# A graph attention layer on one core: short float32 matmuls become three exact bf16 parts

## The chip, the cores and the metric

The kernel runs on one core of one Trainium2 chip. The metric is device time in microseconds (us), from the first to the last instruction with what lies around them, and the median over several runs of the same program. The core's engines work side by side and meet at semaphores: TensorE (PE, matmuls; PEld is its weight loading), VectorE (DVE), ScalarE (ACT), GpSimd (POOL, which here issues gathers from memory) and SyncE (SP, which issues the other transfers).

## What is computed

A network of two graph layers over 3125 nodes of 256 features. The edges are drawn at random, 25000 in both directions and one loop per node, 53125 in all, sorted by the node they go to. The first layer is two graph convolutions with layer norm ahead and a residual. The second, the one that matters here, is an attention layer with two sets of heads (4 of 64 and 8 of 32 features, which the kernel treats as 16 heads of 32):

```python
def _gat_conv(x, src, dst, W, a_src, a_dst, bias, heads, out_ch, n_nodes):
    h = (x @ W).reshape(n_nodes, heads, out_ch)
    alpha_s = jnp.einsum('nhc,hc->nh', h, a_src)
    alpha_d = jnp.einsum('nhc,hc->nh', h, a_dst)
    e = jax.nn.leaky_relu(alpha_s[src] + alpha_d[dst], negative_slope=0.2)
    m = jax.ops.segment_max(e, dst, num_segments=n_nodes)
    ex = jnp.exp(e - m[dst])
    denom = jax.ops.segment_sum(ex, dst, num_segments=n_nodes)
    a = ex / (denom[dst] + 1e-16)
    msg = h[src] * a[:, :, None]
    out = jax.ops.segment_sum(msg, dst, num_segments=n_nodes)
    return out.reshape(n_nodes, heads * out_ch) + bias
```

Its two outputs are joined, go through an ELU, a 512 x 256 projection and a residual.

## The kernel before, in words

The program has several stages (setup, two convolutions, attention). The change lies in the last one alone, which begins near 840 us of the profile. There the edges are worked in chunks of 18 tiles of 128 edges (2304), one chunk for each block of 125 nodes here, 25 in all. A chunk is handled as two halves of nine tiles.

GpSimd gathers, for each tile, the 128 rows of the table that the edges come from (512 features and 16 scores in float32) into `ring`, which has five slots of half a chunk (`pool_phase`, L1866: 18 gathers per chunk). It may write a slot when TensorE has signalled `f.used` for what stood there before, which the denominators do at the end of each half (L1690).

The edges' target nodes are held as one-hot rows: `hotb` (bf16, 128 wide, made by VectorE at L1458), its transpose `hotT` (TensorE L1640, copied out by ScalarE), and `hot`, a float32 copy 125 wide that ScalarE makes (L1755). A matmul with one-hot weights sums edges into nodes, one with the transposed rows spreads nodes' values over edges.

Every engine has a written-out program for one chunk, with the work of the chunks around it folded in: `gat_vector` (L1597), `gat_tensor` (L1705), `gat_scalar` (L1791). One lap of chunk k, for VectorE: multiply the first three, the next six, then the other nine tiles of rows by their attention weights (`weigh`, L1552); in between, copy the scores of chunk k+1 (L1470, waits for its gathers) and scan them for maxima along runs of edges (L1473); carry the maxima across partitions, through two small transposes on TensorE (L1481); finish the sums of the node block k-1 (`node_sums`, `node_rows`); finish the run maxima of k+1 (`whole_runs`, L1488 to L1492); make the one-hot rows of k+2; wait for the nodes' maxima from TensorE (L1510) and work them out (`node_maxima`), at its end as three bf16 parts of a float32 value (L1518 to L1521), wait for them spread over the edges (L1532), and form the weights' exponents (`edge_weights`); ScalarE takes the exponentials (L1777) and the next lap begins.

TensorE in the same lap: 18 sums of weighted rows (L1681, float32, 512 columns), the denominators of each half (L1688, float32, 16 columns), the maxima to nodes of k+1 (`to_nodes`, L1662, float32, 17 columns), the spreading to edges (`to_edges`, L1673, 54 bf16 matmuls of 32 columns), the transposes and projection of the block k-1 (L1695, L1702), and the transposes of one-hot rows (L1640). All waits of an engine are in the order of its program, so that what waits holds up all that is behind it.

A float32 matmul shows as two passes in the profile, each with a weight load of its own. `ch.step` (L68) issues an instruction on VectorE and waits for its end before the next one may read its result.

## Time and profile before

| | us |
|---|---|
| median of 3 runs | 1684.75 (1682.85 to 1689.37) |
| the profiled execution | 1697.18 |
| its span | 1695.7 |
| TensorE busy in it | 1467.2 |
| VectorE busy in it | 1115.2 |
| GpSimd busy in it | 828.8 |
| ScalarE busy in it | 493.4 |
| mean granted TensorE clock | 0.911 of full |

Busy times of different stages stand in one sum here; a stage's own figures come from windows of the trace. A row of the timeline gives the start and the time from the first start to the last end of one or several like instructions, and in brackets how long the engine stood idle ahead of them and who released it.

### The profile page before, as it was taken

The numbers are of one execution on the slowest core, as the hardware profiler recorded it, in microseconds if no ns is written. First come the engines' busy times: TensorE is split into PE (matmuls) and PEld (weight loads), VectorE is DVE, ScalarE is ACT, GpSimd is POOL, SyncE is SP. The second block draws the span as 40 slices with busy tenths as digits, with TensorE's granted clock in tenths as the row PEclk, the third lists the DMA queues.
The fourth block names the chain that finished last, engine by engine and source line by source line (L and its number), as shares of the span: only waits on it lengthen the run. The fifth ranks groups of instructions, "written<-read, shape, count | busy, mean of one in ns | idle before, by whom it ended". The sixth has DMA issues, their size and how long they took to land.

```text
span 1695.7 us, 34899 instructions
## 1 busy us (share of the span) xinstructions
PE 1467.2 (87%) x11390; PEld 1069.0 (63%) x11390; DVE 1115.2 (66%) x2421; ACT 493.4 (29%) x1338; POOL 828.8 (49%) x1241
## 2 busy tenths in 40 slices
PE   3907999999947999996079999999999998999897
PEld 2705888888836888884056556566565665666564
DVE  8758867777723666664057766776767677668764
ACT  1523344333320111111113323322432333233231
POOL 1023221111115655553576786766758678666810
PEclk9957999999978999998569998988979999889998
DMA  7001222222453545443764565656656656665621
GB/s 162 2 4 41 75 75 75 93 76 73 133 142 83 148 149 145 149 145 100 212 177 135 160 199 160 177 144 179 173 139 183 179 168 177 175 173 153 188 79 37
DMA packets 113542, 222.03 MB, mean 131 GB/s; under 512 B 45690, under 2 KB 69179, under 8 KB 113258
## 3 DMA queue, kind: packets, MB, share of 16 engines
q0 software_dynamic: 39712, 127.12, 27.0%
q1 hardware_dynamic: 73712, 93.41, 19.3%
q8 instruction: 65, 1.06, 0.3%
q14 instruction: 53, 0.43, 0.1%
HBM read 176.00 MB, written 44.90 MB: 130 GB/s over the span
## 4 chain that ended last, share of the span: by engine, by line
PE 23%; issue 10%; DVE 9%; POOL 5%; DMA 3%; ACT 2%; SPq 0%; DVEq 0%; POOLq 0%; ACTq 0%
PE bank L1681 12%; POOL ring L1866 5%; PE bank L1662 5%; DVE ring L1552 4%; PE bank L1688 3%; DMA ring<-table,idx 2%; PE bank L1673 1%; DVE pre L1473 1%; PE bank L1695 1%; PE bank L1702 1%; ACT neg L1784 1%; DVE ash L1470 0%; DVE car L1481 0%; ACT pos L1787 0%; ACT ex L1777 0%
## 5 line engine op out<-in xcount | busy, mean ns | idle before, releaser
L1866 POOL DMA_INDIRECT ring<-table,idx x450 | 571.3, 1270 | 242.7 <-issue 136.8
L1681 PE MATMUL bank<-ring,hot 128*125 128x512 f32 x900 | 482.7, 659 | 6.0 <-DVE ring L1552 3.2
L1552 DVE TENSOR_TENSOR ring<-ring,ex 128x1536 f32<-128x1536 f32 (+2 forms) x75 | 249.6, 3356 | 19.6 <-ACT ex L1777 11.7
L848 PE MATMUL bank<-g_one,adj 125*128 125x257 bf16 x1875 | 248.9, 275 | 0.0
L1681 PEld LDWEIGHTS bank<-ring,hot 128*125 128x125 f32 x900 | 165.1, 204 | 125.6 <-issue 119.8
L848 PE MATMUL bank<-g_two,adj 125*128 125x257 bf16 x1875 | 218.6, 274 | 20.0 <-DMA g_two<-parts_d 20.0
L848 PEld LDWEIGHTS bank<-g_two,adj 125*128 125x128 bf16 x1875 | 184.4, 99 | 46.1 <-issue 20.4
L848 PEld LDWEIGHTS bank<-g_one,adj 125*128 125x128 bf16 x1875 | 173.5, 98 | 20.2
L1662 PEld LDWEIGHTS bank<-fl,hot 128*125 128x125 f32 x900 | 127.2, 214 | 46.5 <-issue 46.5
L1784 ACT ACTIVATE neg<-bank,nabT 128x125 f32<-128x125 f32 x100 | 28.2, 366 | 419.0 <-PE bank L1695 419.0
L905 POOL CAST src_v<-src_w 128x18 f32<-128x18 int32 x29 | 11.8, 406 | 252.5 <-DMA cut<-steps_d 252.5
L1662 PE MATMUL bank<-fl,hot 128*125 128x17 f32 x900 | 118.4, 273 | 1.9 <-DVE fl L1492 1.9
L1688 PEld LDWEIGHTS bank<-ex,hot 128*125 128x125 f32 x900 | 105.2, 190 | 13.0 <-issue 13.0
L828 ACT CAST adj<-bank 128x504 bf16<-128x504 f32 (+1 forms) x182 | 96.3, 536 | 49.1 <-PE bank L815 32.1
L1688 PE MATMUL bank<-ex,hot 128*125 128x16 f32 x900 | 104.0, 258 | 0.0
L1510 DVE TENSOR_SCALAR hp<-bank 125x1 f32<-125x1 f32 x25 | 4.0, 159 | 137.7 <-PE bank L1662 137.7
L946 DVE SCALAR_TENSOR_TENSOR acc_b<-acc_b,goes,bank 128x257 f32<-128x257 f32 x50 | 24.2, 483 | 105.5 <-PE bank L848 105.5
L1748 ACT COPY hotT<-bank 128x768 bf16<-128x768 bf16 x75 | 59.9, 798 | 98.9 <-PE bank L1640 98.9
L815 PE MATMUL bank<-oh_d,oh_q 128*128 128x126 bf16 x650 | 66.7, 220 | 12.6 <-ACT adj L828 11.0
L1771 ACT ACTIVATE xs<-self_h,ab 125x32 f32<-125x32 f32 (+1 forms) x300 | 69.2, 356 | 0.0
L1640 PEld LDWEIGHTS bank<-iden_b,hotb 128*128 128x128 bf16 x450 | 30.6, 104 | 58.7 <-issue 25.3
L815 PEld LDWEIGHTS bank<-oh_d,oh_q 128*128 128x128 bf16 x650 | 50.6, 99 | 21.7 <-ACT adj L828 11.9
(294 smaller groups left out, 2119.3 us busy)
## 6 DMA issues: line engine op xcount, KB each, us to landing
adj_d<-adj SPq DMA_DIRECT2D x26, 800.0 KB, 4.3
adj<-adj_d SPq DMA_DIRECT2D x26, 800.0 KB, 4.6
self_h<-table SPq DMA_DIRECT2D x29, 257.8 KB
ring<-table,idx POOLq DMA_INDIRECT x450, 3.9
table<-row SPq DMA_DIRECT2D x25, 257.8 KB
flags_d<-oh_k POOLq DMA_DIRECT2D x29, 172.0 KB, 4.3
rec_f<-flags_d SPq DMA_DIRECT2D x29, 172.0 KB
parts_d<-stage SPq DMA_DIRECT2D x25, 188.0 KB
```

Of the source, the lines that this page charges most:

```text
L815: last = pe.matmul(group_bank(k, g)[:, i * DW:(i + 1) * DW], oh_q[:, k.slot(1, 2), s], oh_d[:, k.slot(1, 2), s], start=True, stop=True)
L828: act.copy(adj[:, k.slot(1, 2), GROUPS[g][0]:GROUPS[g][0] + m, 0:DW], group_bank(k, g)[:, 0:m * DW].rearrange("p (i n) -> p i n", i=m)).th ...
L848: last = pe.matmul(bank[:, 0:w], tile[0:BP, k.slot(0, 2), s], G[g][:, s, lo:lo + w], start=(s == 0 and i == 0), stop=(s == NS - 1 and i == 2))
L1552: dve.tensor_tensor(v, v, w, ALU.mult).then_inc(s_ms, 1)
L1640: last = pe.transpose(pb4b[:, (j % 6) * P:(j % 6 + 1) * P], hotb[:, (2 * u + g) % SLOTS, j % HALF], iden_b[:])
L1662: last = pe.matmul(pb[5][0:BP, 400:401 + HEADS], hot[:, (2 * u + j // HALF) % SLOTS, j % HALF], fl[:, j], start=(j == 0), stop=(j == TILES ...
L1681: pe.matmul(pb[NUMB[u]][0:BP, :], hot[:, q, j], ring[:, q, j * ROW3:j * ROW3 + 2 * D], start=a, stop=z)
L1688: last = pe.matmul(pb[3][0:BP, 0:HEADS], hot[:, (2 * u + g) % SLOTS, j], ex[:, u, g * HALF + j], start=(g == 0 and j == 0), stop=(g == 1 a ...
L1748: act.copy(hotT[:, 6 * m:6 * m + 6], pb4b[:, 0:6 * P].rearrange("p (j n) -> p j n", j=6)).then_inc(s_oc, 1)
L1771: last = act.activation(xs[0:BP, lo:lo + w], self_h[0:BP, u, lo:lo + w], ACT.Copy, scale=ab5[0:BP, u, 1, lo // HW:lo // HW + 1])
L1784: last = act.activation(neg[:, c], x_c, ACT.Relu, bias=nabT[:, c:c + 1], scale=-1.0)
L1866: pool.indirect_dma_start(ring[:, q % SLOTS, j * ROW3:(j + 1) * ROW3], None, table3, bass.IndirectOffsetOnAxis(idx[:, u, t:t + 1], 0)).the ...
```

## The change

The 18 maxima matmuls and both denominators take bf16 one-hot weights (`hotb`, 128 wide) in place of float32 ones (`hot`, 125 wide). A float32 value is given to them as three bf16 parts: the upper 16 bits of the float32 word are read in place, as a bf16 array with a step of two (`high`); VectorE subtracts that part from the value, and from the rest its upper half again. The maxima are 54 matmuls of 17 columns (three parts one after the other into the same sums), the denominators 18 of 48 columns (three parts side by side, added when they are read, by a reduction). The parts to the edges, until now cast to bf16 and subtracted, are made in the same way. The 54 maxima matmuls stand in one piece after two sums of the second half, where three pieces of six stood after two, three and four. Some working tiles are laid over older tensors (`acc`, `xo`, `xs`), and the exponentials have three buffers in place of five.

```diff
+    def mark(self, ins):
+        self.n += 1
+        ins.then_inc(self.sem, 1)
+        return self.n
+
+    def need(self, n):
+        self.eng.wait_ge(self.sem, self.base + n)
...
+def high(ap):
+
+    return ap.bitcast(BF16)[..., 1::2]
...
-            fl = sc("fl", [P, TILES, HEADS + 1])
+            fl = sc("fl", [P, TILES, 3, HEADS + 1])
...
-            ex = sc("ex", [P, UNROLL, TILES, HEADS])
-            xs = sc("xs", [P, 2 * D])
+            ex = sc("ex", [P, 3, TILES, 3, HEADS])
+            xs = wg[:, 1].rearrange("p i n -> p (i n)")
...
-                dve.tensor_copy(fl[:, :, HEADS], rec_f[:, u, LASTF])
-                dve.tensor_tensor(fl[:, :, 0:HEADS].rearrange("p j h -> p h j"), pre[:],
-                                  rec_f[:, u, LASTF].unsqueeze(1).to_broadcast([P, HEADS, TILES]), ALU.mult).then_inc(s_fl, 1)
+                dve.tensor_copy(fl[:, :, 0, HEADS], rec_f[:, u, LASTF])
+                whole = ch.mark(dve.tensor_tensor(fl[:, :, 0, 0:HEADS].rearrange("p j h -> p h j"), pre[:],
+                                                  rec_f[:, u, LASTF].unsqueeze(1).to_broadcast([P, HEADS, TILES]),
+                                                  ALU.mult))
+                if before is not None:
+                    sum_ready = rows_added(dve, ch, *before)
+                ch.need(whole)
+                rest = ch.mark(dve.tensor_tensor(fl[:, :, 1], fl[:, :, 0], high(fl[:, :, 0]), ALU.subtract))
+                if before is not None:
+                    inverse = rows_inverse(dve, ch, sum_ready)
+                ch.need(rest)
+                dve.tensor_tensor(fl[:, :, 2], fl[:, :, 1], high(fl[:, :, 1]), ALU.subtract).then_inc(s_fl, 1)
+                if before is not None:
+                    rows_divided(dve, ch, inverse)
...
-                t = tmp[b, 0:2 * HEADS]
-                ch.step(dve.tensor_copy(rb[b, 0], rr[b]))
-                ch.step(dve.tensor_tensor(t, rr[b], rb[b, 0], ALU.subtract))
-                ch.step(dve.tensor_copy(rb[b, 1], t))
-                dve.tensor_tensor(rb[b, 2], t, rb[b, 1], ALU.subtract).then_inc(s_r3, 1)
+                ch.step(dve.tensor_tensor(rr[b, 1], rr[b, 0], high(rr[b, 0]), ALU.subtract))
+                dve.tensor_tensor(rr[b, 2], rr[b, 1], high(rr[b, 1]), ALU.subtract).then_inc(s_r3, 1)
...
                     dve.tensor_tensor(v, v, w, ALU.mult).then_inc(s_ms, 1)
+                    x3 = ex[:, NUMB[u]]
+                    if g == 0 and a == 0:
+                        rest = ch.mark(dve.tensor_tensor(x3[:, :, 1], x3[:, :, 0], high(x3[:, :, 0]), ALU.subtract))
+                    elif g == 0:
+                        ch.need(rest)
+                        dve.tensor_tensor(x3[:, :, 2], x3[:, :, 1], high(x3[:, :, 1]), ALU.subtract).then_inc(s_xd, 1)
...
-                dve.tensor_copy(dsum[b], pb[3][b, 0:HEADS]).then_inc(s_dc, 1)
+                dve.tensor_reduce(dsum[b], pb[3][b, 0:3 * HEADS].rearrange("p (i h) -> p h i", i=3),
+                                  AX.X, ALU.add).then_inc(s_dc, 1)
...
-                    pe.wait_ge(f.hot, it * 2 * UNROLL + 2 * u + 2)
                     pe.wait_ge(s_fl, k + 1)
                 for j in js:
-                    last = pe.matmul(pb[5][0:BP, 400:401 + HEADS], hot[:, (2 * u + j // HALF) % SLOTS, j % HALF],
-                                     fl[:, j], start=(j == 0), stop=(j == TILES - 1))
+                    for i in range(3):
+                        last = pe.matmul(pb[5][:, 400:401 + HEADS], hotb[:, (2 * u + j // HALF) % SLOTS, j % HALF],
+                                         high(fl[:, j, i]), start=(j == 0 and i == 0),
+                                         stop=(j == TILES - 1 and i == 2))
...
                 if g == 0:
                     pe.wait_ge(s_dc, k + 1)
+                    pe.wait_ge(s_xd, k + 1)
                 for j in range(HALF):
-                    last = pe.matmul(pb[3][0:BP, 0:HEADS], hot[:, (2 * u + g) % SLOTS, j], ex[:, u, g * HALF + j],
+                    last = pe.matmul(pb[3][:, 0:3 * HEADS], hotb[:, (2 * u + g) % SLOTS, j],
+                                     high(ex[:, NUMB[u], g * HALF + j].rearrange("p i h -> p (i h)")),
                                      start=(g == 0 and j == 0), stop=(g == 1 and j == HALF - 1))
```

In `gat_tensor` the wait for `f.hot` moves to the lap's start, and the order of the second half changes. On TensorE, from the denominators of the first half to the spreading over edges, in the middle of a lap, before (`fl` the maxima, `rb` the parts to the edges, `xo` the block's rows, `bank` a PSUM bank):

```order
L1688 MATMUL bank<-ex,hot 125x16 x9
L1681 MATMUL bank<-ring,hot 125x512 x2
L1662 MATMUL bank<-fl,hot 125x17 x6
L1681 MATMUL bank<-ring,hot 125x512
L1662 MATMUL bank<-fl,hot 125x17 x6
L1681 MATMUL bank<-ring,hot 125x512
L1662 MATMUL bank<-fl,hot 125x17 x6
L1695 MATMUL bank<-ident,xo 128x125 x4
L1681 MATMUL bank<-ring,hot 125x512 x2
L1673 MATMUL bank<-rb,hotT 128x32 x54
```

And now (`wg` is the tensor in which the block's rows lie now, `rr` the parts to the edges):

```order
L1729 MATMUL bank<-ex,hotb 128x48 x9
L1721 MATMUL bank<-ring,hot 125x512 x2
L1701 MATMUL bank<-fl,hotb 128x17 x54
L1721 MATMUL bank<-ring,hot 125x512
L1737 MATMUL bank<-ident,wg 128x125 x4
L1721 MATMUL bank<-ring,hot 125x512 x2
L1713 MATMUL bank<-rr,hotT 128x32 x54
```

The maxima are in one piece, and one sum fewer stands ahead of the spreading to the edges; that sum follows behind.

On VectorE, from the product that ends the run maxima to the one-hot rows, before:

```order
L1492 TENSOR_TENSOR fl<-pre,rec_f 128x16x18
L1577 TENSOR_TENSOR xo<-xs,acc 125x512
L1578 SCALAR_TENSOR_TENSOR rd<-den,ab 125x16
L1579 RECIPROCAL rd<-rd 125x16
L1580 TENSOR_TENSOR xo<-xo,rd 125x512
L1458 TENSOR_TENSOR hotb<-iota_h,rec_f 128x1152 x2
```

And now, where the two subtractions on `fl` stand between the steps of the block's rows, and the signal to TensorE goes with the second of them:

```order
L1506 TENSOR_TENSOR fl<-pre,rec_f 128x16x18
L1606 TENSOR_TENSOR wg<-wg,arow 125x512
L1607 SCALAR_TENSOR_TENSOR rd<-den,ab 125x16
L1512 TENSOR_TENSOR fl<-fl 128x18x17
L1613 RECIPROCAL rd<-rd 125x16
L1516 TENSOR_TENSOR fl<-fl 128x18x17
L1619 TENSOR_TENSOR wg<-wg,rd 125x512
L1472 TENSOR_TENSOR hotb<-iota_h,rec_f 128x1152 x2
```

At the start of a lap VectorE now has two subtractions on the exponentials, one behind each of the first two weighings:

```order
L1574 TENSOR_TENSOR ring<-ring,ex 128x3x512
L1577 TENSOR_TENSOR ex<-ex 128x18x16
L1574 TENSOR_TENSOR ring<-ring,ex 128x6x512
L1580 TENSOR_TENSOR ex<-ex 128x18x16
L1630 TENSOR_TENSOR res<-bank,side_c 125x256
```

Before, the two weighings followed each other and the result after them.

## Rows read from the trace of the kernel before

**Rows 1.** The page: busy time of each engine, and the chain by engine.

```profile
PE 1467.2 (87%) x11390; PEld 1069.0 (63%) x11390; DVE 1115.2 (66%) x2421; ACT 493.4 (29%) x1338; POOL 828.8 (49%) x1241
...
PE 23%; issue 10%; DVE 9%; POOL 5%; DMA 3%; ACT 2%; SPq 0%; DVEq 0%; POOLq 0%; ACTq 0%
```

**Rows 2.** Windows: length, busy time (instructions) of each engine, clock, DMA share, GB/s.

```profile
1200.30:1231.20 30.90, 30.70 (x197) 19.44 (x197) 23.89 (x50) 7.96 (x27) 23.59 (x18) 0.94 0.67 182
1231.20:1270.10 38.90, 38.36 (x199) 25.02 (x197) 23.80 (x50) 10.75 (x29) 21.93 (x18) 0.74 0.53 145
868.80:1619.80 751.00, 714.96 (x4451) 456.45 (x4449) 540.32 (x1109) 242.39 (x654) 530.51 (x411) 0.92 0.61 168
1619.80:1695.70 75.90, 62.92 (x323) 39.34 (x321) 43.36 (x80) 19.53 (x62) 0.92 (x1) 0.91 0.15 40
```

**Rows 3.** The weighing line L1552: durations in ns, first and last start.

```profile
L1552 DVE TENSOR_TENSOR ring<-ring,ex x75: 1757/3351/4960, 865.1 to 1658.4; 128x1536 f32<-128x1536 f32 x25, 128x3072 f32<-128x3072 f32 x25, 128x4608 f32<-128x4608 f32 x25
```

**Rows 4.** Timeline of TensorE in one lap: start, length, what, idle before.

```profile
1204.98 4.46 PE L1681 MATMUL bank<-ring,hot 128*125 128x512 f32 x10
...
1210.48 2.04 PE L1688 MATMUL bank<-ex,hot 128*125 128x16 f32 x18
1212.37 1.96 PE L1681 MATMUL bank<-ring,hot 128*125 128x512 f32 x4
1214.17 1.38 PE L1662 MATMUL bank<-fl,hot 128*125 128x17 f32 x12
1215.40 1.10 PE L1681 MATMUL bank<-ring,hot 128*125 128x512 f32 x2
...
1222.28 1.51 PE L1673 MATMUL bank<-rb,hotT 125*128 125x32 bf16 x54 [0.20 <-DVE rb L1521]
...
1228.90 2.09 PE L1688 MATMUL bank<-ex,hot 128*125 128x16 f32 x18
```

**Rows 5.** Timeline of VectorE, the same lap and the start of the next.

```profile
1207.51 0.41 DVE L1481 TENSOR_TENSOR_SCAN car<-cpT 16x128 f32<-16x128 f32 x1
...
1210.67 0.46 DVE L1490 TENSOR_TENSOR pre<-pre,tmp 128x288 f32<-128x288 f32 x1
...
1211.25 0.65 DVE L1492 TENSOR_TENSOR fl<-pre,rec_f 128x288 f32<-128x288 f32 x1
...
1220.00 0.16 DVE L1510 TENSOR_SCALAR hp<-bank 125x1 f32<-125x1 f32 x1 [4.61 <-PE bank L1662]
...
1221.21 0.18 DVE L1518 CAST rb<-rr 125x32 bf16<-125x32 f32 x1
...
1223.09 0.68 DVE L1585 SCALAR_TENSOR_TENSOR xcT<-neg,pos 128x500 f32<-128x500 f32 x1 [0.62 <-ACT neg L1789]
...
1226.48 5.03 DVE L1552 TENSOR_TENSOR ring<-ring,ex 128x1536 f32<-128x1536 f32 x2 [0.51 <-ACT ex L1777]
...
1233.38 4.96 DVE L1552 TENSOR_TENSOR ring<-ring,ex 128x4608 f32<-128x4608 f32 x1
1238.25 0.40 DVE L1481 TENSOR_TENSOR_SCAN car<-cpT 16x128 f32<-16x128 f32 x1
```

**Rows 6.** GpSimd's group, 882 to 1640 us: count, busy, mean ns, idle by releaser.

```profile
L1866 POOL DMA_INDIRECT ring<-table,idx x405 | 520.8, 1286 | 219.0 <-issue 113.0 <-PE bank L1688 104.7 <-DMA side_c<-side 1.2
```

**Rows 7.** Timeline of GpSimd: single gathers.

```profile
1227.40 1.67 POOL L1866 DMA_INDIRECT ring<-table,idx  x1 [0.30 <-issue]
...
1233.17 0.94 POOL L1866 DMA_INDIRECT ring<-table,idx  x1 [0.30 <-issue]
1234.42 4.74 POOL L1866 DMA_INDIRECT ring<-table,idx  x1 [0.31 <-issue]
...
1297.97 2.96 POOL L1866 DMA_INDIRECT ring<-table,idx  x1 [0.30 <-issue]
```

**Rows 8.** Waits, 880 to 1660 us: total us, times, longest.

```profile
DVE ash L1470 <- DMA ring<-table,idx: 19.2, 6, 3.4
```

**Rows 9.** Timeline of TensorE at the first chunk's maxima.

```profile
850.97 7.71 PE L1662 MATMUL bank<-fl,hot 128*125 128x17 f32 x36 [1.90 <-DVE fl L1492]
```

More of the change, by code:

```diff
@@ L1402, in gnn @@
             rd = sc("rd", [P, HEADS])
-            acc = sc("acc", [P, 2 * D])
-            xo = sc("xo", [P, 2 * D])
+            acc = arow[:, 0]
+            xo = wg[:, 0].rearrange("p i n -> p (i n)")
             nabT = sc("nabT", [P, 4])
@@ L1433, in gnn @@
             s_ms = sem("s_ms")
+            s_xd = sem("s_xd")
             s_xs = sem("s_xs")
@@ L1482, in carry, with whole_runs @@
                 dve.tensor_tensor(cin[:, 1:P], car[:, 0:P - 1], cpT[:, 2, 1:P], ALU.add).then_inc(s_ci, 1)
-            def whole_runs(dve, ch, k, u):
+            def whole_runs(dve, ch, k, u, before=None):
                 dve.wait_ge(s_tb, k + 1)
@@ L1542, in edge_weights, with weigh @@
                 dve.tensor_scalar(et[:], et[:], 0.0, None, ALU.min).then_inc(s_et, 1)
-            def weigh(dve, k, u, g):
+            def weigh(dve, ch, k, u, g):
                 dve.wait_ge(s_ex, k + 1)
@@ L1571, in node_sums, with rows_added @@
                 dve.sem_inc(s_nf, 1)
-            def node_rows(dve, ch, k, u):
+            def rows_added(dve, ch, k, u):
                 b = slice(0, BP)
@@ L1577, in node_rows, with rows_inverse, rows_divided @@
                 dve.tensor_tensor(xo[b], xs[b], acc[b], ALU.add)
-                ch.step(dve.scalar_tensor_tensor(rd[b], den[b], 1e-16, ab5[b, u, 1], ALU.add, ALU.add))
-                ch.step(dve.reciprocal(rd[b], rd[b]))
+                return ch.mark(dve.scalar_tensor_tensor(rd[b], den[b], 1e-16, ab5[b, u, 1], ALU.add, ALU.add))
+            def rows_inverse(dve, ch, sum_ready):
+                b = slice(0, BP)
+                ch.need(sum_ready)
+                return ch.mark(dve.reciprocal(rd[b], rd[b]))
+            def rows_divided(dve, ch, inverse):
+                b = slice(0, BP)
+                ch.need(inverse)
                 dve.tensor_tensor(wide(xo[b]), wide(xo[b]), over(rd[b]), ALU.mult).then_inc(s_xr, 1)
@@ L1600, in gat_vector @@
                 k = it * UNROLL + u
-                weigh(dve, k, u, 0)
+                weigh(dve, ch, k, u, 0)
                 if first < 1:
@@ L1607, in gat_vector @@
                     read_den(dve, k - 1)
-                weigh(dve, k, u, 1)
+                weigh(dve, ch, k, u, 1)
                 if last < 2:
@@ L1613, in gat_vector @@
                 if last < 2:
-                    whole_runs(dve, ch, k + 1, (u + 1) % UNROLL)
-                if first < 2:
-                    node_rows(dve, ch, k - 1, (u - 1) % UNROLL)
+                    whole_runs(dve, ch, k + 1, (u + 1) % UNROLL, (k - 1, (u - 1) % UNROLL) if first < 2 else None)
+                elif first < 2:
+                    rows_divided(dve, ch, rows_inverse(dve, ch, rows_added(dve, ch, k - 1, (u - 1) % UNROLL)))
                 if last == 0:
@@ L1672, in to_edges @@
                     for i in range(3):
-                        last = pe.matmul(pb[bank][:, c:c + 2 * HEADS], hotT[0:BP, j], rb[0:BP, i],
+                        last = pe.matmul(pb[bank][:, c:c + 2 * HEADS], hotT[0:BP, j], high(rr[0:BP, i]),
                                          start=(i == 0), stop=(i == 2))
@@ L1709, in gat_tensor @@
                     pe.wait_ge(s_nf, k)
+                pe.wait_ge(f.hot, it * 2 * UNROLL + 2 * u + 2)
                 pe.wait_ge(s_ms, 3 * k + 1)
@@ L1720, in gat_tensor @@
                 pe.wait_ge(s_ms, 3 * k + 3)
-                sums(pe, u, 1, range(0, 1))
-                for i in range(3):
-                    sums(pe, u, 1, range(i + 1, i + 2))
-                    if last < 2:
-                        to_nodes(pe, *nxt, range(i * (TILES // 3), (i + 1) * (TILES // 3)))
+                sums(pe, u, 1, range(0, 2))
+                if last < 2:
+                    to_nodes(pe, *nxt)
+                sums(pe, u, 1, range(2, 3))
                 if first < 2:
                     out_turn(pe, k - 1)
-                sums(pe, u, 1, range(4, 6))
+                sums(pe, u, 1, range(3, 5))
                 if last < 2:
                     to_edges(pe, k + 1)
-                sums(pe, u, 1, range(6, 7))
+                sums(pe, u, 1, range(5, 6))
                 if first < 2:
                     out_project(pe, k - 1)
+                sums(pe, u, 1, range(6, 7))
+                if last == 0:
+                    turn_hot(pe, *at(it, u, 2), 0)
                 sums(pe, u, 1, range(7, 8))
                 if last == 0:
-                    turn_hot(pe, *at(it, u, 2), 0)
+                    turn_hot(pe, *at(it, u, 2), 1)
                 sums(pe, u, 1, range(8, 9))
-                if last == 0:
-                    turn_hot(pe, *at(it, u, 2), 1)
                 denominators(pe, k, u, 1)
@@ L1871, in rows_wait @@
                 eng.wait_ge(f.rows[q % SLOTS], (it * 2 + (q // SLOTS + 1)) * 16 * HALF)
-            FIRST, LOOP = 135, 120
+            FIRST, LOOP = 140, 125
             with nc.Block() as block:
@@ L1920, in _ @@
                     node_sums(dve, ch, k, UNROLL - 1)
-                    node_rows(dve, ch, k, UNROLL - 1)
+                    rows_divided(dve, ch, rows_inverse(dve, ch, rows_added(dve, ch, k, UNROLL - 1)))
                     elu(dve, k)
```

11 lines of the change are left out of this document (5 added, 6 removed).

## The prediction

> **What bounds the kernel now.** I read the page first: TensorE is busy 87% of the span and stands first in the chain that ended last, but only with 23% of it; no single engine owns the end [rows 1]. So the windows by stage came next. The change touches only the attention stage, about 865 us to the end. From 868.8 to 1619.8 us TensorE is busy 715.0 of 751.0 us, VectorE 540.3, GpSimd 530.5, at a granted clock of 0.92; one lap (one chunk of 2304 edges) took 30.9 us at 0.94, the next 38.9 us at 0.74 [rows 2]. The mean lap comes from the weighing lines: the first of 25 weighings starts at 865.1, the last of all at 1658.4, and a chunk's last weighing starts 6.9 us after its first (1226.48 to 1233.38), so 24 laps take 1658.4 - 6.9 - 865.1 = 786.4 us, 32.8 us each [rows 3, 5]. The rest is read inside one lap, per engine.
>
> TensorE, full clock: five float32 sums (ten passes) take 4.46 us, the denominators of half a chunk 2.04 and 2.09 us, one third of the run maxima 1.38 us; next to them 54 bf16 matmuls of 32 columns take 1.51 us together [rows 4]. The engine hardly stands still: that is what a bound engine looks like.
>
> VectorE, same lap: from one carry scan (1207.51) to the next (1238.25) 30.7 us, in which it waits 4.61 us for TensorE's maxima, 0.62 for the ELU's parts and 0.51 for the exponentials: 25.0 us of work of its own [rows 5].
>
> GpSimd: 405 gathers in the long stretch, 1286 ns each plus 0.30 us of issue ahead of each [rows 7]: 18 of them, one lap, take 18 x 1.586 = 28.5 us. It waits 104.7 us for TensorE to free a slot [rows 6]. This is the second engine in line. An undisturbed gather takes 0.94 us; the long ones stand beside VectorE: a weighing runs from 1233.38 for 4.96 us, and the gather that begins at 1234.42 takes 4.74 us and ends 0.8 us after the weighing does; one of 1.67 us begins under the weighing of 1226.48, and 2.96 us is what the middle weighing costs in another lap [rows 5, 7]. So a gather waits until VectorE's operation with two SBUF operands has ended.
>
> The Trainium skill, "SBUF — State Buffer", section "Who interferes with whom", tells of the port that VectorE and GpSimd share, and says of `tensor_tensor` that it "takes only the pair's read interface, and descriptor generation needs the write interface: inferred": by that a gather would not wait behind a weighing. The trace disagrees here (4.74 us against 0.94), so the sum below goes by the row; what the rule would make of the time is the second rival.
>
> **The change part by part.** TensorE per lap. Removed: 18 float32 maxima matmuls (three thirds of 1.23 us from start to start: 1214.17 to 1215.40) 3.7 us, and both denominators, 2 x 1.9 (1210.48 to 1212.37) = 3.8 us. Added: 54 bf16 maxima matmuls, priced by the 54 of the same kind to the edges, 1.4 us, and 18 bf16 denominators of 48 columns at 28 ns, 0.5 us [rows 4]. Net -5.6 us: 30.9 becomes 25.3 at full clock. The trace does not show a moving operand read at every second bf16 word; bounds are nothing, and, from the float32 passes of 17 columns (1.38 us for 12), 115 ns each, (54 + 18) x 0.09 = 6.5 us, which would eat the gain. I take nothing, since the operand has 17 to 48 columns and the 54-row is nearest.
>
> VectorE per lap. Added: four subtractions of 288 or 306 elements. The nearest row is the 288-element maximum at 0.46 us, so 1.84 us; from the two 16-wide casts (0.18 us) below and the strided product (0.65 us) above, 0.7 to 2.6 us. Removed: two casts with their waits, 0.44 us. The reduction that replaces the copy of the sums adds under 0.1 us [rows 5]. Net +1.4 us: 26.4 us of own work. The finished maxima now leave VectorE about 1.8 us later (the two subtractions, with the added rows and the reciprocal put between them), and TensorE, which reaches them after two sums instead of one, will stand still for some 2 us ahead of them; 1.4 us later they are ready, while VectorE still has division, one-hot rows and the small preparations to do, so the 4.61 us wait goes. What is left of waiting in the lap are the exponentials (0.5 us) and, behind the 54 matmuls to the edges, the ELU and edge weights, about 1.5 us. The lap of VectorE and TensorE together: 26.4 + 0.5 + 1.5 = 28.4 us, 29.0 with some 0.6 us for stretches at the lower clock.
>
> GpSimd per lap. Nothing of its code changes, but its cover does. In about half of the laps it now rests, waiting for a slot, while VectorE weighs the first two parts; such a lap does not pay the 1.67 - 0.95 = 0.72 us and 2.96 - 0.95 = 2.0 us. When TensorE frees slots earlier the rest goes and every lap pays: 28.5 + 2.7 / 2 = 29.9 us. The four new subtractions have both operands in SBUF and hold gathers as well: between 0 (each falls beside gathers' free time) and 1.84 us (each is waited for in full); I take the middle, 0.9. So 30.8 us, more than the 29.0 us of the other two. GpSimd becomes the bound, at 29.9 to 31.7 us.
>
> Other edits: working tiles that lie in place of older ones, a semaphore on the third part of the weights that is set some 10 us before TensorE asks, and the wait for the float32 one-hot rows, now at the lap's start, long met: nothing; if one of them bit, it would be a wait at the lap's first sum. The transposes of the next one-hot rows go one sum earlier: nothing, ScalarE copies them behind.
>
> Sum against the profiled execution, 1697.2 us (its span is 1695.7): 405 gathers are 22.5 laps, 22.5 x (32.8 - 30.8) = 45 us. Ahead of the loop the first chunk's maxima stand alone on the path, at half clock, with 7.71 us [rows 9]; as 54 bf16 matmuls 1.6, with the new subtractions 5 us less. Behind the last gather stand 75.9 us [rows 2], two laps and the end, without gathers: each saves its denominators (2 x 1.9 us [rows 4]) less two subtractions, 5 us in all. Together 55 us. The profiled execution was 12.4 us above the median of the runs, 1684.75; the sum taken off the median gives 1630 us, -3.3%. With 29.9 to 31.7 us per lap: 22.5 x 2.9 + 10 = 75 and 22.5 x 1.1 + 10 = 35 us, 1610 to 1650.
>
> **Rivals.** First, GpSimd loses more than 0.9 us per lap to the new subtractions: their full 1.84 us, and the rows arriving late more often, as they do now in six places (19.2 us in all [rows 8]), which puts a lap at 32 to 33 us. For it: the new ones follow directly on operations that hold gathers too, so waits add up. Against it: they are short. Saving 22.5 x 0.3 + 10, about 17 us or less: around 1668, in the worst case no change.
>
> Second, the new subtractions and the first two weighings don't hold GpSimd beyond today's, and the lap falls to the 29.0 us of VectorE and TensorE: 22.5 x 3.8 + 10 = 95 us, 1590 us. For it: GpSimd rests 104.7 us today. Against it: its 28.5 us already contain stalls that only the rests keep down. The Trainium skill's sentence quoted above would give this outcome, since gathers at 18 x (0.95 + 0.30) = 22.5 us would never bound; the trace speaks against the rule, not against the outcome.
>
> Third, slower: TensorE's clock. It now has 5 us of standing still per lap, in two or three places. The lap at 0.74 took 38.9 us although TensorE had work throughout [rows 2]: the clock fell in a stretch of small float32 matmuls. If standing still ahead of the maxima lowers the granted clock to a mean of 0.74, TensorE's 25.3 us become 34.2 us, and the lap is longer than 32.8: 22.5 x 1.4 - 5, about 27 us more, 1712 us. It decides from a mean clock of 0.77 downwards (25.3 / 32.8). Against it: in the stretch as a whole the clock is 0.92, and small matmuls become fewer.
>
> **How the numbers follow.** Forecast, GpSimd bounds at about 30.8 us: 0.57. First rival 0.12, half of it within 0.5% (8 us, about what a measurement of this kernel can tell from no change). Second 0.20. Third 0.11, slower. Faster 0.57 + 0.20 + 0.06 = 0.83, same 0.06, slower 0.11. The likeliest one's own range is 1610 to 1650; the range for 8 in 10 takes in most of the second rival and of the first: 1585 to 1675.
>
> **What would show it.** Right: gathers' waits for TensorE fall from 104.7 us to under 40; the mean gather rises from 1286 to about 1400 ns; VectorE's copy of the neighbours' scores waits for gathers in most laps; the wait for the maxima (4.61 us) is gone; 54 maxima matmuls take 1.4 to 1.6 us and half a chunk's denominators under 0.4. TensorE's busy time in the stretch falls by some 130 us. Wrong: gathers still wait over 80 us (second rival, when the lap is at 29), a clock under 0.8 in the stretch (third), bf16 matmuls of over 50 ns each (the strided operand), or subtractions of over 0.65 us.

## The result and the profile after

The changed kernel takes 1638.42 us (median of 4 runs, 1636.70 to 1641.69), the kernel before 1687.06 us (4 runs, 1682.85 to 1700.98): ratio 0.970, 95% interval 0.964 to 0.976, so 2.4% to 3.6% faster. The prediction was 1630 us, with 1610 to 1650 as the likeliest case's own range. The profiled execution after took 1641.69 us with a span of 1640.2; its span is 55.5 us below that of before. Ratios and their intervals leave out executions that lie more than 1.5% above the fastest of the same kernel.

The page of the changed kernel, the lines that answer to [rows 1]:

```profile
PE 1323.4 (81%) x11390; PEld 904.7 (55%) x11390; DVE 1147.4 (70%) x2471; ACT 493.5 (30%) x1338; POOL 871.1 (53%) x1241
...
POOL 20%; issue 13%; PE 9%; DMA 4%; DVE 3%; ACT 1%; SPq 0%; POOLq 0%; DVEq 0%; ACTq 0%
```

TensorE is busy 143.8 us less. The chain of waits has changed its leader: GpSimd stands first with 20% (before 5%), TensorE fell from 23% to 9%.

The weighing line, as in [rows 3]:

```profile
L1574 DVE TENSOR_TENSOR ring<-ring,ex x75: 1757/3352/5005, 861.2 to 1606.1; 128x1536 f32<-128x1536 f32 x25, 128x3072 f32<-128x3072 f32 x25, 128x4608 f32<-128x4608 f32 x25
```

The first chunk's weighing starts at 861.2 us, the last chunk's at 1599.8 (6.3 us ahead of the last weighing of all): 24 laps in 738.6 us, 30.78 us each, against 32.8. The 55.5 us are 49.2 in these laps, 3.9 ahead of them and 2.4 behind them.

GpSimd's group from 862 to 1600 us (columns as in [rows 6]), and single gathers as in [rows 7]:

```profile
L1909 POOL DMA_INDIRECT ring<-table,idx x417 | 580.8, 1393 | 132.0 <-issue 122.5 <-PE bank L1729 8.9 <-DMA side_c<-side 0.6
...
1200.17 1.67 POOL L1909 DMA_INDIRECT ring<-table,idx  x1 [0.30 <-issue]
1202.14 3.33 POOL L1909 DMA_INDIRECT ring<-table,idx  x1 [0.30 <-issue]
...
1213.36 4.58 POOL L1909 DMA_INDIRECT ring<-table,idx  x1 [0.30 <-issue]
```

GpSimd hardly rests: its waits for TensorE fell from 104.7 us to 8.9. The price is what [rows 7] showed now and then: one lap pays the first, the middle and the last weighing one after another (1.67, 3.33 and 4.58 us where an undisturbed gather takes 0.95). The mean gather rose from 1286 ns in [rows 6] (1300 in the window of the table below) to 1393 ns. Counted in the timelines of the attention stage, 44 gathers took over 1.5 us before: one at each of 23 last weighings, but only 11 at first and 10 at middle ones. After, there are 70: 23 at last, 22 at first and 24 at middle weighings, and one of 1.55 us beside none. All but this one end 0.81 to 0.83 us after the weighing that they meet. 18 gathers with their issue are 18 x (1.393 + 0.294) = 30.4 us, and with 0.4 us of waits that is the lap.

VectorE in the same lap, and its waits from 862 to 1600 us (total, times, longest), which answer to [rows 5] and [rows 8]:

```profile
1210.70 0.28 DVE L1484 COPY ash<-ring 128x144 f32<-128x144 f32 x1 [5.15 <-DMA ring<-table,idx]
...
1221.99 0.47 DVE L1512 TENSOR_TENSOR fl<-fl 128x306 f32<-128x306 f32 x1
...
1222.54 0.43 DVE L1516 TENSOR_TENSOR fl<-fl 128x306 f32<-128x306 f32 x1
...
1225.55 0.16 DVE L1535 TENSOR_SCALAR hp<-bank 125x1 f32<-125x1 f32 x1
...
DVE ash L1484 <- DMA ring<-table,idx: 64.4, 19, 5.7
DVE xcT L1624 <- ACT neg L1832: 29.8, 23, 2.6
DVE hp L1535 <- PE bank L1701: 0.6, 1, 0.6
```

The wait for the maxima, 4.61 us in [rows 5], is gone: `hp` starts without one, and in the whole loop it waited 0.6 us. In its place the copy of the neighbours' scores waits for gathers, 19 times, 64.4 us in all (before 6 times, 19.2 us).

TensorE, as in [rows 4], and the first chunk's maxima, as in [rows 9]:

```profile
1212.13 0.37 PE L1687 MATMUL bank<-ident,cpk 128*16 128x128 f32 x1 [6.55 <-DVE cpk L1490]
...
1212.72 6.25 PE L1721 MATMUL bank<-ring,hot 128*125 128x512 f32 x10
...
1220.02 0.39 PE L1729 MATMUL bank<-ex,hotb 128*128 128x48 bf16 x9
...
1223.03 1.53 PE L1701 MATMUL bank<-fl,hotb 128*128 128x17 bf16 x54 [0.82 <-DVE fl L1516]
...
1227.50 1.51 PE L1713 MATMUL bank<-rr,hotT 125*128 125x32 bf16 x54
...
853.54 1.61 PE L1701 MATMUL bank<-fl,hotb 128*128 128x17 bf16 x54 [2.88 <-DVE fl L1516]
```

54 maxima matmuls take 1.53 us and half a chunk's denominators 0.39. The 54 to the edges, as many and as wide as before, take 1.51 us with the operand read at every second bf16 word (`rr`), and took 1.51 with the plain one (`rb`, [rows 4]): the step of two costs nothing that shows. TensorE now waits 6.55 us for VectorE, which waits for gathers; the clock granted in that lap is 0.90 (0.50, the lower of its two levels, from 1212.1 to 1215.0 us, right behind the wait, and 1.00 from 1219.0 on), and ten passes behind the wait take 6.25 us (4.46 in [rows 4]). Windows of single laps show what that costs. First three laps of before, of which the first two are neighbours, then three laps of after (columns as in [rows 2]):

```profile
960.70:990.40 29.70, 29.17 (x197) 18.88 (x197) 23.91 (x49) 10.76 (x29) 19.72 (x16) 1.00 0.60 166
990.40:1028.10 37.70, 33.82 (x197) 21.60 (x196) 23.96 (x50) 10.76 (x29) 27.17 (x21) 0.86 0.63 178
...
1458.00:1492.30 34.30, 33.83 (x197) 21.66 (x197) 23.85 (x50) 10.76 (x29) 21.87 (x18) 0.85 0.61 169
```

```profile
1199.30:1232.10 32.80, 25.43 (x198) 13.53 (x196) 25.27 (x52) 10.75 (x29) 26.70 (x21) 0.90 0.67 187
1232.10:1259.70 27.60, 23.41 (x198) 12.70 (x196) 25.14 (x52) 10.75 (x29) 21.74 (x16) 1.00 0.63 175
1446.60:1476.90 30.30, 25.92 (x198) 13.72 (x196) 25.17 (x52) 10.75 (x29) 24.82 (x19) 0.89 0.67 184
```

Before, a lap at full clock took 29.7 us, TensorE busy in 29.17 of it; GpSimd, waiting for its slots, got 16 gathers done. It owed them to the next lap: 21 gathers, a clock of 0.86, 37.7 us. Of the 24 laps six took 29.4 to 29.7 us and twelve over 33, up to 38.9; the mean is 32.8. Six of the twelve long laps have 21 gathers, like the one shown. The other six, with 18 to 20, are filled by TensorE itself, which is busy in them but for about half a microsecond: 33.83 of 34.30 us at a clock of 0.85 in the third lap shown, 38.36 of 38.90 at 0.74 in the longest (1226.5 to 1265.4). So half of the long laps repaid gathers, and the other half were TensorE's own work, in four of the six at a clock of 0.85 or less. After, TensorE needs 23.41 us at full clock and mostly 25 to 26.5 at 0.89 to 0.90, less than the gathers in either, so nearly every lap goes at their pace: 27.6 us with 16 of them, 30.3 with 19, 32.8 with 21, none over 33.3. The mean, 30.8, is longer than the good laps of before; the gain lies in the long ones, of both kinds.

### The profile page after: what moved, and what is told of

The parts are those of the page before. It is cut to its first block, busy times and chain, and to the rows that moved or that the text cites. A ratio compares the mean times of both kernels' runs of the same rounds, so it can differ in the third digit from the quotient of the medians.

```text
span 1640.2 us, 34974 instructions
## 1 busy us (share of the span) xinstructions
PE 1323.4 (81%) x11390; PEld 904.7 (55%) x11390; DVE 1147.4 (70%) x2471; ACT 493.5 (30%) x1338; POOL 871.1 (53%) x1241
## 4 chain that ended last, share of the span: by engine, by line
POOL 20%; issue 13%; PE 9%; DMA 4%; DVE 3%; ACT 1%; SPq 0%; POOLq 0%; DVEq 0%; ACTq 0%
POOL ring L1909 20%; PE bank L1721 6%; DMA ring<-table,idx 3%; PE bank L1744 1%; PE bank L1701 1%; DVE pre L1487 1%; PE bank L1713 0%; DMA side_c<-side 0%; PE bank L1687 0%; PE bank L1737 0%; DVE arow L1597 0%; DVE arow L1599 0%; PE bank L1679 0%; DVE fl L1506 0%; ACT neg L1827 0%
## 5 line engine op out<-in xcount | busy, mean ns | idle before, releaser
L1909 POOL DMA_INDIRECT ring<-table,idx x450 | 613.5, 1363 | 152.8 <-issue 143.2
L1721 PE MATMUL bank<-ring,hot 128*125 128x512 f32 x900 | 488.5, 667 | 8.8 <-issue 8.5
L1721 PEld LDWEIGHTS bank<-ring,hot 128*125 128x125 f32 x900 | 171.2, 210 | 144.0 <-issue 139.4
L1687 PE MATMUL bank<-ident,cpk 128*16 128x128 f32 x25 | 8.7, 348 | 116.4 <-DVE cpk L1490 116.4
L1484 DVE COPY ash<-ring 128x144 f32<-128x144 f32 x50 | 13.7, 283 | 91.2 <-DMA ring<-table,idx 91.2
L1814 ACT ACTIVATE wg<-self_h,ab 125x32 f32<-125x32 f32 (+1 forms) x300 | 69.2, 356 | 0.0
L1679 PE MATMUL bank<-iden_b,hotb 128*128 128x128 bf16 x450 | 39.3, 226 | 26.4 <-DVE hotb L1472 19.4
L1701 PEld LDWEIGHTS bank<-fl,hotb 128*128 128x128 bf16 x1350 | 36.0, 97 | 41.7 <-DVE fl L1516 41.7
```

What stands on the lines that cost most here:

```text
L1679: last = pe.transpose(pb4b[:, (j % 6) * P:(j % 6 + 1) * P], hotb[:, (2 * u + g) % SLOTS, j % HALF], iden_b[:])
L1701: last = pe.matmul(pb[5][:, 400:401 + HEADS], hotb[:, (2 * u + j // HALF) % SLOTS, j % HALF], high(fl[:, j, i]), start=(j == 0 and i == 0) ...
L1721: pe.matmul(pb[NUMB[u]][0:BP, :], hot[:, q, j], ring[:, q, j * ROW3:j * ROW3 + 2 * D], start=a, stop=z)
L1814: last = act.activation(xs[0:BP, lo:lo + w], self_h[0:BP, u, lo:lo + w], ACT.Copy, scale=ab5[0:BP, u, 1, lo // HW:lo // HW + 1])
L1909: pool.indirect_dma_start(ring[:, q % SLOTS, j * ROW3:(j + 1) * ROW3], None, table3, bass.IndirectOffsetOnAxis(idx[:, u, t:t + 1], 0)).the ...
```

## The experiments

Each lap can be taken apart in the same way: 18 gathers at their mean, with the issue ahead of each, plus what GpSimd waited for TensorE. The table has, from each kernel's trace, the mean lap (starts of the first and the last chunk's first weighing, 24 laps), the mean gather and the wait per lap (GpSimd's group in the loop), and that sum. It meets the measured lap to 0.3 us, as it must, since GpSimd's busy and idle times fill the lap: the sum shows where GpSimd's time goes, and not by itself what bounds the lap. So two numbers are compared: how long a gather is held, and how long GpSimd stands.

| kernel | time, us | ratio to before (95%) | lap | gather, ns | wait per lap | sum |
|---|---|---|---|---|---|---|
| before (profiled) | 1687.06 | 1 | 32.83 | 1300 | 4.6 | 33.0 |
| after | 1638.42 | 0.970 (0.964-0.976) | 30.78 | 1393 | 0.4 | 30.7 |
| e1_den_only | 1681.27 | 0.996 (0.993-1.000) | 32.06 | 1419 | 1.6 | 32.3 |
| e2_max_only | 1645.53 | 0.975 (0.970-0.980) | 30.78 | 1368 | 0.8 | 30.8 |
| e10_one_piece | 1713.77 | 1.015 (1.007-1.024) | 33.56 | 1327 | 4.6 | 33.7 |
| e11_bf16_pieces | 1649.43 | 0.981 (0.977-0.986) | 31.15 | 1329 | 1.9 | 31.1 |
| e6_no_split | 1634.76 | 0.969 (0.964-0.974) | 30.66 | 1397 | 0.0 | 30.6 |
| e5_16_gathers (16 per lap) | 1594.26 | 0.946 (0.942-0.950) | 29.05 | 1417 | 1.8 | 29.1 |
| e4_short_rows | 1646.96 | 0.977 (0.973-0.981) | 31.17 | 1421 | 0.1 | 31.1 |
| e7_before_psum | 1658.37 | 0.983 (0.979-0.988) | 31.13 | 1000 | 7.9 | 30.9 |
| e3_weights_psum | 1572.85 | 0.933 (0.928-0.939) | 27.85 | 992 | 4.7 | 27.6 |
| e8_elu_later | 1564.80 | 0.929 (0.925-0.932) | 27.84 | 997 | 4.6 | 27.7 |
| e9_hot_split | 1558.84 | 0.925 (0.919-0.931) | 27.51 | 1007 | 4.1 | 27.3 |

Ratios go by the runs of before beside each kernel, whose medians lie between 1684.7 and 1690.4. Two kernels whose intervals overlap are not told apart by their times.

**Which part brings the time.** First the two halves of the change, each alone.

```diff
 e1_den_only = before with the change's weigh and denominators:
+    rest = ch.mark(dve.tensor_tensor(x3[:, :, 1], x3[:, :, 0], high(x3[:, :, 0]), ALU.subtract))
+    last = pe.matmul(pb[3][:, 0:3 * HEADS], hotb[...], high(ex[...]), ...)
 e2_max_only = before with the change's whole_runs, to_nodes, order on TensorE:
+    for i in range(3):
+        last = pe.matmul(pb[5][:, 400:401 + HEADS], hotb[...], high(fl[:, j, i]), ...)
```

> The kernel before with the denominators alone in bf16 parts (two subtractions on VectorE per lap, maxima still float32 in three pieces, tiles laid over as in the change). TensorE loses 3.3 us of work per lap, VectorE gains 0.9. Theory (GpSimd's gathers take over as the bound as soon as TensorE gives them room): the lap falls from 32.8 to about 30.9, about 1644 us, nearly all of the whole change's gain; gathers' waits for TensorE fall below 45 us. Rival (the gain is TensorE's work taken off the path, part by part): 3.3 of 5.6 us, so 29 of the change's 49 us, about 1658 us.

> The kernel before with the maxima alone in bf16 parts and in one piece (two subtractions on VectorE per lap; denominators and the parts to the edges as before). TensorE loses 2.3 us per lap, VectorE gains 0.9; the first chunk's maxima lose 6 us once. Theory: lap about 31.2, about 1647 us, and the gains of this part and of the denominators' part add up to clearly more than the whole change's 49 us. Rival: 2.3 of 5.6 us per lap, about 20 us and less than 29 in any case, about 1665 us, and the two parts add up to the whole.

The denominators alone came to 1681.27 us: both expectations missed, it is 0.0% to 0.7% faster. The maxima alone gave 1645.53 us, a time as expected, and nearly the whole gain. But the rest of that expectation failed: the two gains, 0.4% and 2.5%, add up to about the 3.0% of the whole change, as the rival had it, and not to clearly more. Both halves take the same from TensorE (its busy time falls from 1467.2 to 1381.6 us in the one, to 1386.5 in the other). So room on TensorE by itself is not what counts. What VectorE and GpSimd waited for, in the loop of e1_den_only:

```profile
DVE hp L1525 <- PE bank L1684: 77.2, 23, 5.2
...
L1890 POOL DMA_INDIRECT ring<-table,idx x410 | 581.9, 1419 | 155.8 <-issue 118.8 <-PE bank L1711 35.8 <-DMA side_c<-side 1.2
```

VectorE still stands 3.4 us per lap for the float32 maxima (in before 123.5 us in 23 waits, 5.4 per lap). GpSimd's waits fell by 3.0 us per lap, but its gathers with their issue became 2.3 us per lap longer. In the timelines 24 middle weighings hold a gather here (10 before, 21 in e2_max_only), and the gathers at the last weighings take 5.45 us in the mean (4.82 before, 4.98 in e2_max_only). Why GpSimd meets the weighings in this way is not settled, and so neither is why this half gives so little.

Then the two things that are new about the maxima, the type and the place, apart:

```diff
 e10_one_piece = before, float32 maxima in one piece:   e11_bf16_pieces = e2_max_only, maxima in three pieces:
-    sums(pe, u, 1, range(0, 1))                        (the opposite, and the sums behind in the order of before)
-    for i in range(3):
-        sums(pe, u, 1, range(i + 1, i + 2))
-        to_nodes(pe, *nxt, range(i * (TILES // 3), (i + 1) * (TILES // 3)))
+    sums(pe, u, 1, range(0, 2))
+    to_nodes(pe, *nxt)
     ...  (the sums behind in the order of the changed kernel)
```

> The kernel before, with its float32 maxima put in one piece after two sums of the second half (the order of the changed kernel) instead of three pieces with a sum ahead of each; nothing in bf16 parts, nothing else changed. Theory (what the lap lost in the kernel before was the maxima's way, VectorE to TensorE and back, and of it the 1.9 us of two sums that stand between the pieces come out): lap 32.8 less 1.9 is 30.9, times 23 is 44 us, so about 1645, between 1638 and 1655. Rival (the float32 matmuls themselves, about 7 us of the way, are what VectorE waits for, and the sums between the pieces ran while TensorE would have waited for VectorE anyway): 0 to 12 us, 1675 to 1687. In between the order and the type share the gain.

> The version of e2_max_only (the maxima in bf16 parts, the denominators in float32), with the maxima in the three pieces of the kernel before, a sum ahead of each: the type changed and the order not, the counterpart of e10_one_piece. Theory (the lap is 18 gathers at their mean plus what GpSimd waits for TensorE, and bf16 takes 5.6 us out of the way to the free slot): the two sums between the pieces put 1.9 us back into the way, of which the gathers, which set the lap at 30.0 us plus waits in e2_max_only, cover most; lap 30.8 to 31.6, so 1645 to 1667. Rival (the one piece is needed for the gain, as the order without the type was not): lap near 32.8, 1675 to 1690.

The place alone made it 0.7% to 2.4% slower, outside both expectations; the type alone gave 1649.43 us, in the theory's range. So the gain is the type's, and the new place adds at most a few us to it (1649.43 against 1645.53, with intervals that overlap). Two neighbouring laps of e10_one_piece in windows, and two of its waits, then the same two waits in before:

```profile
994.40:1023.30 28.90, 28.90 (x198) 19.07 (x197) 23.86 (x49) 10.75 (x29) 18.63 (x14) 1.00 0.53 141
1023.30:1062.60 39.30, 34.65 (x197) 21.50 (x196) 23.99 (x50) 10.75 (x29) 29.69 (x22) 0.83 0.66 182
...
DVE hp L1510 <- PE bank L1662: 75.0, 23, 7.6
DVE xcT L1585 <- ACT neg L1789: 52.8, 22, 3.0
```

```profile
DVE hp L1510 <- PE bank L1662: 123.5, 23, 11.0
...
DVE xcT L1585 <- ACT neg L1789: 17.0, 21, 1.2
```

The wait for the maxima did shrink, from 123.5 us to 75.0, and a lap at full clock is 0.8 us shorter than in before (28.9, TensorE busy from end to end). But TensorE has as much work as before, GpSimd's waits for its slots stay as they were (105.6 us, before 104.7), and in 28.9 us GpSimd got only 14 gathers done. The next lap had 22 and took 39.3 us. A shorter good lap was paid back with more in the bad one; and against the 48.5 us that the wait shrank stand 35.8 us more at the ELU's parts and 26.0 more for late rows (45.2 us here, 19.2 before). In e11_bf16_pieces TensorE has less to do, GpSimd waits less for its slots, and its row and that of the wait read:

```profile
L1904 POOL DMA_INDIRECT ring<-table,idx x413 | 549.0, 1329 | 166.3 <-issue 121.7 <-PE bank L1725 44.6
...
DVE hp L1536 <- PE bank L1698: 39.1, 24, 3.9
```

**What bounds the changed kernel.** The forecast said GpSimd, through gathers that VectorE holds. Four kernels ask that.

```diff
 e3_weights_psum (e7_before_psum: the same on before):
-    w = ex[:, NUMB[u], g * HALF + a:g * HALF + z, 0].unsqueeze(3).to_broadcast(...)
+    w = exw[:, g * HALF + a:g * HALF + z].unsqueeze(3).to_broadcast(...)      # exw = pb[6], PSUM
+    act.activation(exw, et[:], ACT.Exp).then_inc(s_ex, 1)                     # a second exponential, to PSUM
 e4_short_rows:   a gather brings 396 of the 528 words of a row
 e5_16_gathers:   for j in range(HALF) -> range(HALF - 1), 16 gathers per lap instead of 18
 e6_no_split:     the four subtractions of parts two and three are left out
```

> The changed kernel, with the attention weights written by ScalarE to a PSUM bank as well, from where the three weighings read them, so that a weighing has one operand in SBUF instead of two. Work on VectorE and TensorE is the same, ScalarE has one more exponential of 0.45 us per lap. Theory (a gather waits for VectorE's operations with two SBUF operands, and gathers bound the lap): the mean gather falls from 1393 to 1150 ns or less, the lap to the 29.0 us of VectorE and TensorE, about 1597 us, and gathers wait for TensorE again (over 60 us). Rival 1 (gathers wait behind any long VectorE operation, or for their own transfers): gathers and time unchanged, 1630 to 1646 us. Rival 2 (VectorE and TensorE bound the lap, gathers merely follow): gathers get shorter, time unchanged.

> The changed kernel with 8 gathers for each half chunk instead of 9 (the ninth tile of each half is zero, so its edges are left out). Other work the same. Theory: GpSimd's lap loses two gathers of 1.25 us, 30.5 to 28.0 us, below the 28.6 us of VectorE and TensorE; the time falls to 1580 to 1590 us and gathers wait for TensorE (over 25 us). Rival (VectorE and TensorE bound the lap): unchanged, 1630 to 1646 us.

> The changed kernel, each of its 450 gathers fetching 128 rows of 396 words instead of 528 (a quarter of the bytes left out; the rest of a row is zero, and the rows are others than the reference's). Number of gathers and all other work the same. Theory (a gather costs GpSimd its issue and what VectorE holds, not the transfer): mean gather 1360 to 1400 ns, time within 1% of the changed kernel, 1625 to 1645 us, less what faster landing gives, at most 5 us. Rival (the transfers bound the lap): bytes fall by 25%, the lap to the 28.6 us of VectorE and TensorE, about 1585 us.

> The changed kernel without the four subtractions on the maxima and the weights: the second and third parts are zero throughout, so only the upper halves count; all matmuls stay. Theory (GpSimd bounds, and the subtractions cost only what they hold it): 0 to 0.9 us per lap, middle 0.5, about 1626 us (1616 to 1638). Rival (VectorE's own work is on the path): 1.7 us per lap, about 1597 us.

With the weights in PSUM, so that a weighing has one operand in SBUF instead of two, e3_weights_psum takes 1572.85 us, 24 us less than the theory said. A weighing of the same length as ever, two gathers that begin under it, the group, and VectorE's longest wait in the loop:

```profile
1198.72 4.95 DVE L1575 TENSOR_TENSOR ring<-ring,bank 128x4608 f32<-128x4608 f32 x1
...
1199.46 0.94 POOL L1912 DMA_INDIRECT ring<-table,idx  x1 [0.30 <-issue]
1200.70 0.95 POOL L1912 DMA_INDIRECT ring<-table,idx  x1 [0.30 <-issue]
...
L1912 POOL DMA_INDIRECT ring<-table,idx x417 | 413.8, 992 | 227.3 <-issue 118.3 <-PE bank L1731 107.5 <-DMA side_c<-side 1.5
...
DVE xcT L1626 <- ACT neg L1835: 31.1, 22, 2.6
```

No gather is held by a weighing any more: 0.94 us under it, where 4.58 stood in the changed kernel; the longest in the loop takes 1.40 us (5.72 there), the mean is 992 ns. GpSimd waits for TensorE again, 107.5 us. That a weighing holds gathers through its second SBUF operand is shown by this. The Trainium skill, "SBUF — State Buffer", section "Who interferes with whom", has it that a VectorE instruction with at most one SBUF input, outside certain fast modes, does not contend with GpSimd; e3_weights_psum agrees, with 0.94 us. The sentence of that section which the prediction quoted, by which two SBUF inputs would leave descriptor generation alone, does not fit these gathers: 4.58 us. But a gather here also takes its row numbers from SBUF (`idx`), and no run separates that reading from the making of descriptors.

e5_16_gathers took 1594.26 us, 44 us less for two gathers fewer per lap, a little above its range; its rival, no change, is out. e4_short_rows moved a quarter fewer bytes per gather and gained nothing: 1646.96 us, just above its range and 8.5 more than the changed kernel (their intervals overlap), with gathers of 1421 ns. The transfer is not what binds. e6_no_split, 1634.76 us, is within its range, and its group answers the one open term of the sum:

```profile
L1899 POOL DMA_INDIRECT ring<-table,idx x417 | 582.7, 1397 | 127.0 <-issue 126.7 <-PE bank L1718 0.3
```

Without the four subtractions a gather takes 1397 ns, as long as with them (1393). Again 70 gathers take over 1.5 us. So the subtractions hold nothing that the mean shows.

> The kernel before with the attention weights read by the weighings from a PSUM bank, as in the run on the changed kernel, nothing else. Theory (before, the float32 maxima between VectorE's halves of the lap bound, gathers only now and then): gathers get as short as in the changed kernel (about 1000 ns), but the time falls only by the waits for rows, some 10 to 25 us, about 1672 us. Rival (gathers bound the kernel before as well): the same gain as on the changed kernel, about 65 us, about 1625 us.

On the kernel before, the same step gave 1658.37 us, 27 less: slightly more than the theory, far from its rival. Its gathers are as short, but GpSimd waits 7.9 us per lap, and the lap is 31.13 us:

```profile
L1869 POOL DMA_INDIRECT ring<-table,idx x417 | 417.1, 1000 | 304.4 <-PE bank L1690 188.1 <-issue 114.2 <-DMA side_c<-side 2.1
```

So the engines other than GpSimd need 31.1 us before and 27.85 us after the change: the change is worth 3.3 us per lap where gathers are not held, and 2.05 where they are.

**What comes next, and a faster version.** In e3_weights_psum VectorE waits 31.1 us for the ELU's parts. Two further steps were tried on it:

```diff
 e8_elu_later, on e3_weights_psum:
+    edge_weights(dve, ch, k + 1)          # VectorE: edge weights ahead of the ELU
     elu(dve, k - 1)
+    edge_exp(act, k + 1, nxt[1])          # ScalarE: exponentials ahead of its own rows
     own_rows(act, k, u, first == 2)
     (TensorE: out_project behind the sums 6 and 7 instead of ahead of them)
 e9_hot_split, on e8_elu_later:
+    edge_hot(dve, ch, *at(it, u, 2), [0])
     node_maxima(dve, ch, k + 1, (u + 1) % UNROLL)
+    edge_hot(dve, ch, *at(it, u, 2), [1]) # second half, 0.75 us, into the wait
     (TensorE: to_edges one sum earlier)
```

> The run with weights in PSUM (1572.85 us), in which VectorE waits 1.7 us per lap for the ELU's parts, with the ELU behind the edge weights on VectorE, the exponentials ahead of the node's own rows on ScalarE, and the projection two sums later on TensorE. Theory (VectorE's lap bounds that run at 28.6 us): the wait and the ELU's 0.68 us go behind the exponentials, the lap falls by 1.5 to 2.3 us, 1520 to 1540 us. Rival (slots freed later, or ScalarE's transposed rows later, become the wait): 1565 us or more.

> The version of e8_elu_later, with the one-hot table's two halves (0.71 us each on VectorE) apart: the second half behind the node maxima, where VectorE waited 47.0 us in 24 laps for the edges' matmuls (1.5 us where it does), and these matmuls one sum earlier on TensorE. Theory (that wait is on the path): the node maxima start 0.7 us earlier and the table's half fills the wait, so the lap falls by 0.7 to 0.9 us from 27.84, times 23 is 16 to 21 us: 1544 to 1549. Rival (VectorE waits as long at the end of the maxima on TensorE, or TensorE for the parts of the values): no gain, 1560 to 1568.

e8_elu_later took 1564.80 us, where its rival had put it. The wait for the ELU's parts (31.1 us) is gone, and one for the edges' matmuls, 3.5 us in e3_weights_psum, has grown to 44.5 us in its place. e9_hot_split took 1558.84 us, 6 less, just under its rival's range; the intervals of the three overlap, so neither step is shown to gain. The wait of VectorE on `et` in the loop, first of e8_elu_later, then of e9_hot_split, there with TensorE's wait for the maxima:

```profile
DVE et L1555 <- PE bank L1715: 44.5, 23, 3.2
```

```profile
DVE et L1555 <- PE bank L1717: 35.2, 23, 2.5
...
PE bank L1705 <- DVE fl L1517: 36.9, 22, 1.9
```

The two engines now wait for each other in turn, some 1.5 us per lap each. e9_hot_split beats both kernels, by 7.5% (6.9% to 8.1%) the kernel before.

## Why the prediction was right, and where it was not

- **TensorE, -5.6 us per lap.** At full clock a lap's busy time went from 29.17 us (960.7 to 990.4) to 23.41 (1232.1 to 1259.7): -5.8. The level was misread: the 30.9 us from which the prediction took 5.6 are the length of a lap at a clock of 0.94, so its 25.3 us at full clock are 1.9 too many. The strided bf16 operand cost nothing, as taken.
- **VectorE, +1.4 us.** 23.9 us busy per lap before, 25.2 after: +1.3. The subtractions took 0.43 to 0.47 us, priced at 0.46.
- **The maxima's wait goes.** It did, down to 0.6 us in the loop. But the prediction took TensorE's 5.6 us as one sum, as if each part counted alike; by e1_den_only the denominators' share, 85.6 us of TensorE over 25 chunks, hardly counts by itself, and why is settled only in part.
- **The lap of VectorE and TensorE, 28.4 to 29.0 us.** 27.85 with gathers not held (e3_weights_psum): about 0.6 to 1.1 too much.
- **GpSimd becomes the bound, at 30.8 us.** Measured 30.78, and 30.4 of it are gathers with their issue. The mechanism, lost rests, is seen by count: first and middle weighings held 21 gathers before and hold 46 after. The two terms that made it were both mis-sized, in opposite directions. The lost rests were priced at 1.35 us; 18 gathers now take 30.6 us even without the new subtractions (e6_no_split), 2.1 more than the 28.5 of before. The subtractions' hold was priced at 0.9, the middle of 0 and 1.84; e6_no_split puts it at nothing (1397 against 1393 ns). The middle between two bounds was no better than the lower one; the errors happened to cancel.
- **The sum, 55 us.** The spans differ by 55.5: 49.2 in the laps, 3.9 ahead of the loop (5 predicted; its maxima went from 7.71 to 1.61 us) and 2.4 behind it. The prediction split it otherwise: 45 in 22.5 laps and 5 in the last laps and the end; by the measured lap these are 46 and 5.5. The medians differ by 48.6 only. The failed step is the last one: the sum was made against an execution that stood 12.4 us above the median, and was taken off the median whole. Executions of before spread from 1682.85 to 1700.98 us, those of after over 5 us; so what the change takes off depends on how many long laps an execution of before had, which is argued, not shown. The forecast was 8.4 us low: some 6 are the sum's 55 against 48.6, and some 2 the median of before, 1687.06 with its fourth run instead of 1684.75.
- **First rival,** new subtractions that cost GpSimd more than 0.9 us: refuted by e6_no_split. Late rows did come more often (64.4 us instead of 19.2), as a consequence of the bound, not as a cost beside it: in e3_weights_psum they are 0.6 us.
- **Second rival,** gathers not held beyond today's: did not happen, as 1393 ns shows. e3_weights_psum makes it happen and arrives at 1572.85, lower than the 1590 worked out for it.
- **Third rival,** the clock: 0.90 in the loop (0.92 before), nowhere near 0.77. The clock does fall in TensorE's new waits, but with 23.4 to 26 us of work in a lap of 30.8 it has the time.

What the prediction did not use is how unlike the laps of before were. It spoke of rests in about half of them, but priced a mean lap of 32.8 us; the good ones, 29.7 us, were already shorter than the 30.8 it forecast for after. The gain came from the long ones, and in half of these TensorE, not GpSimd, filled the lap.

## What to carry to other kernels

Where a producer runs ahead through a few slots, split the lap of the consumer into the producer's own work and its waits, over many laps: a lap that looks better because one wait is shorter (28.9 us in e10_one_piece) may only put off work that the next lap pays for. Do not price matmul time alike wherever it stands: 80 to 90 us off TensorE gave under 1% in one place (e1_den_only) and 1.4% to 3% in another, where two engines wait for it in turn (e2_max_only, e11_bf16_pieces); what makes the difference is not fully settled here. And before moving work, look at what holds the engine that issues the gathers: one operand moved from SBUF to PSUM was worth 65 us on the changed kernel, more than the whole change (49 us), though only 27 us on the kernel before, where GpSimd was not the bound.

## What the runs showed of the hardware

- A VectorE multiplication of two SBUF operands holds a gather issued under it until 0.81 to 0.83 us after its own end (4.58 us instead of 0.95; 69 of the 70 gathers of over 1.5 us in the changed kernel, all 44 before), the same multiplication with one operand in PSUM does not (0.94), and takes as long itself (4.95 us).
- Short subtractions with both operands in SBUF (0.43 to 0.47 us, four per lap) do not lengthen the mean gather (1393 ns with, 1397 without).
- A bf16 operand read at every second word, the upper half of a float32, costs nothing that shows: 54 matmuls of 32 columns take 1.51 us with it, and took 1.51 on plain bf16 [rows 4]; 54 of 17 columns take 1.53.
- A quarter fewer bytes in a gathered row shortens neither the gather on GpSimd (mean 1421 ns, 1393 with all of them; median 946 against 947) nor the kernel.
